# The first attention stage rebuilt: 32-row score tiles, one head per unit, sums by a matrix of ones, projection and norm in the same block

**Profile.** One profiled execution on the slowest core, in us unless ns is written; L12 is line 12 of the kernel. 1 busy time (PEld: TensorE's weight loads), 2 busy tenths in 40 slices (PEclk: granted clock), 3 DMA queues, 4 the chain that ended last, 5 costly groups with the idle time before them and its releaser, 6 DMA issues. The chain is left out here.

```text
span 350.4 us, 6283 instructions; the slowest of 8 cores (344.0 to 350.4 us)
## 1 busy us (share of the span) xinstructions
PE 298.1 (85%) x2208; PEld 257.7 (74%) x2208; DVE 212.8 (61%) x561; ACT 186.8 (53%) x512; POOL 124.8 (36%) x165
## 2 busy tenths in 40 slices
PE   2385999876889999999888999999988987888756
PEld 1284866544879999999677999999977765675445
DVE  4399888737478667676437766667731033778320
ACT  2049988815366555665524656656544241487242
POOL 9208422005373665658207566553400021000000
PEclk9998799995899999999969999999999999999978
DMA  7998840005269599657405725720110000600000
GB/s 195 261 347 309 234 156 4 1 2 182 67 177 308 194 306 345 206 166 242 139 2 156 262 95 176 245 62 0 54 67 2 0 1 0 242 0 2 0 2 15
DMA packets 10800, 45.77 MB, mean 131 GB/s; under 512 B 1169, under 2 KB 2065, under 8 KB 9362
## 3 DMA queue, kind: packets, MB, share of 16 engines
q1 hardware_dynamic: 7746, 30.09, 26.5%
q0 software_dynamic: 2592, 14.68, 13.0%
q10 hardware_dynamic: 432, 0.61, 0.7%
HBM read 45.24 MB, written 0.13 MB: 129 GB/s over the span
## 5 line engine op out<-in xcount | busy, mean ns | idle before, releaser
L1077 ACT ACTIVATE wide_psS<-wide_psS,wide_nmax 128x257 f32<-128x257 f32 x64 | 28.4, 444 | 50.4 <-DVE wide_nmax L1133 50.4
L795 POOL TENSOR_TENSOR wide_qkv<-wide_qkv_full,wide_qkv 128x768 fp32r<-128x768 f32 x22 | 40.0, 1841 | 16.7 <-DMA wide_qkv_full<-in_qkv 14.8
L900 POOL TENSOR_TENSOR wide_v<-wide_v_full,wide_v 128x512 fp32r<-128x512 f32 x16 | 20.5, 1280 | 54.5 <-ACT wide_v L1071 54.5
L512 ACT ACTIVATE gqa_Sm<-gqa_Sm,gqa_nmax 128x256 f32<-128x256 f32 x64 | 31.7, 498 | 3.5 <-DVE gqa_nmax L585 3.4
L989 PE MATMUL wide_psS<-wide_qk 128*128 128x258 f32 x192 | 31.0, 295 | 0.4 <-DVE wide_Pr L1143 0.4
L1012 PE MATMUL wide_psC<-wide_PT,wide_v 128*128 128x256 f32 x192 | 30.8, 296 | 0.0
L1116 DVE SCALAR_TENSOR_TENSOR wide_qk<-wide_psQ,cols,wide_qk 128x512 fp32r<-128x512 f32 x32 | 23.9, 745 | 11.1 <-ACT wide_qk L1064 11.1
L1022 PE MATMUL wide_psO<-wide_wo,wide_ctxT 128*128 128x256 f32 x128 | 30.3, 379 | 0.0
L1133 DVE TENSOR_REDUCE wide_nmax<-wide_psS 128x1 f32<-128x257 f32 x64 | 24.3, 418 | 8.0 <-PE wide_psS L989 8.0
L1064 ACT ACTIVATE wide_qk<-wide_psQ,cols 128x512 fp32r<-128x512 f32 x32 | 22.0, 688 | 13.0 <-PE wide_psQ L952 12.4
L1143 DVE TENSOR_SCALAR wide_Pr<-wide_psS,wide_rec 128x256 f32<-128x256 f32 x64 | 28.0, 480 | 1.1
(11 more groups left out here) (242 smaller groups left out, 721.7 us busy)
## 6 DMA issues: line engine op xcount, KB each, us to landing
wide_qkv_full<-in_qkv SPq DMA_DIRECT2D x16, 768.0 KB, 5.8
wide_qkv<-in_qkv POOLq DMA_DIRECT2D x11, 768.0 KB, 6.4
wide_wo<-in_wo SPq DMA_DIRECT2D x16, 256.0 KB, 4.5
wide_qkv_last<-in_qkv POOLq DMA_DIRECT2D x5, 768.0 KB, 4.8
value_rows<-in_bv SPq DMA_DIRECT2D x2, 1024.0 KB, 16.1
learned_value_rows<-in_bias_v SPq DMA_DIRECT2D x2, 1024.0 KB, 19.0
mlp_w<-in_w_fc SPq DMA_DIRECT2D x2, 1024.0 KB, 12.6
mlp_w<-in_mlp_w SPq DMA_DIRECT2D x2, 1024.0 KB, 6.6
```

Source lines behind the costliest of these rows:

```text
L512: ins = nc.scalar.activation(Sm[:, n % SM, columns], Sm[:, n % SM, columns], ACT.Exp, bias=nmax[:, n % SM, j:j + 1], scale=-1.0, accum_out ...
L795: pool.tensor_tensor(self.qkv[g % self.QKV_RING][:, 1, piece], self.qkv_full[:, g % 2, piece], self.qkv[g % self.QKV_RING][:, 0, piece].bi ...
L1077: nc.scalar.activation(psS[:, n % RING, 0:KS], psS[:, n % RING, 0:KS], ACT.Exp, bias=nmax[:, n % 4:n % 4 + 1], accum_out=sums[:, h % 2, qt ...
```

**Starting point.**

| | before |
|---|---|
| median of 3 runs (lowest to highest) | 351.51 us (350.68 to 352.32) |
| the profiled execution, its own time | 352.3 us |
| its span on the slowest core | 350.4 us |
| spans of the eight cores | 344.0 to 350.4 us |
| busy share of the span: TensorE, VectorE, ScalarE, GpSimd | 85%, 61%, 53%, 36% |
| first score of the first stage | 22.6 us |
| last transposes of the first stage | 70.4 us |
| first statistics of the wide stage's norm | 83.3 us |

**Computes.**

```python
q = hidden_state @ Wq + bq
k = encoder_hidden_state @ Wk + bk
v = encoder_hidden_state @ Wv + bv
q = q.reshape(b, l, KVH, GROUPS, HD).transpose(0, 2, 3, 1, 4)
k = k.reshape(b, s, KVH, HD).transpose(0, 2, 1, 3)
v = v.reshape(b, s, KVH, HD).transpose(0, 2, 1, 3)
scores = jnp.einsum('bkgld,bksd->bkgls', q, k) * scale
scores = scores + encoder_attention_mask[:, :, None, :, :]
attn = jax.nn.softmax(scores, axis=-1)
out = jnp.einsum('bkgls,bksd->bkgld', attn, v)
out = out.transpose(0, 3, 1, 2, 4).reshape(b, l, H)
out = out @ Wo + bo
x = out + hidden_state
mu = jnp.mean(x, axis=-1, keepdims=True)
var = jnp.var(x, axis=-1, keepdims=True)
return (x - mu) * jax.lax.rsqrt(var + EPS) * gamma + beta
```

**Patch.** The stage has 32 units, one head for all 256 queries each. Scores are products over 32 rows of one head's stacked features, on the row tile of that head, so no zeroed columns are needed. The first two groups of heads are projected with copied weight columns, so that they leave the projection already stacked; the other six still go through the selection matrices. ScalarE's exponentials no longer give sums: a product with a matrix of ones, as large as that for the contexts, gives each sum already spread over its features, and VectorE inverts it there. ScalarE copies 20 of the 32 transposed units and VectorE 12 (before, the pieces of 512 columns were 8 and 24). Residual, bias, projection and norm follow in the same block, with bias and residual added by TensorE. The context is split at the start of the stage. The large fill of `Qz` is gone, the selection matrices are loaded later, the wide stage's first weights earlier, and the second layer's value rows are loaded and subtracted in wide1.

```diff

...
+    def scalar(self, act):
+        self.nc.scalar.copy(self.parts[0][:, :].rearrange("p c s -> p (c s)"),
+                            self.cT[:, :].rearrange("p c s -> p (c s)")).then_inc(self.high_ready, 1)
+    def gpsimd(self, pool):
+        pool.wait_ge(self.high_ready, 1)
+        self.nc.gpsimd.tensor_tensor(self.parts[1][:, :].rearrange("p c s -> p (c s)"),
+                                     self.cT[:, :].rearrange("p c s -> p (c s)"),
+                                     self.parts[0][:, :].rearrange("p c s -> p (c s)").bitcast(F32), ALU.subtract
...
+def gqa_attention(k, X, xT, cT, g_w, first_w, sel, g_wo, biases, copies, mask, rows, ident, ones_at, ones, loaded,
+                  load, load_act, prepare, prepare_more, between, context):
...
+    UNITS = KC * HALF
+    SM = 4
+    RECENT = 8
+    k.push()
+    psS = k.ps(f"{name}_psS", [P, 2, BANK])
...
+    JOBS = [("k", 0, J0, "dve", -1), ("q", 0, J1, "dve", -1), ("k", 1, T0, "dve", -1), ("q", 1, T1, "dve", -1),
+            ("v", 0, C0, "dve", -1), ("raw k", 0, J0, "dve", 0), ("raw q", 0, J1, "dve", 1), ("ks", 1, J0, "act", 3),
+            ("qs", 1, J1, "dve", 4), ("raw q", 1, J0, "dve", 6), ("ks", 2, J1, "act", 7), ("qs", 2, J0, "dve", 9),
+            ("ks", 3, J1, "act", 10), ("qs", 3, J0, "act", 12)]
+    FIRST = 5
...
+    def unit(i):
+        return (0, i // J, i % J) if i < HALF else (1, i % G, i // G - J)
+    def slot(i):
+        return i if i < HALF else HALF + (i - HALF) % RECENT
+    def copier(i):
+        return "dve" if i % 8 in (1, 4, 6) else "act"
...
+        def _(pe):
...
+            def score(i):
+                c, g, j = unit(i)
+                n = c * G + g
+                for kind in "kq":
+                    pe.wait_ge(*freed_by(named(kind, n) if n < 2 else named(kind + "s", n // 2)))
+                if i >= 2:
+                    pe.wait_ge(maxed, NT * (i - 1))
+                own = slice(32 * j, 32 * (j + 1))
+                for t in range(NT):
+                    ins = nc.tensor.matmul(psS[:, i % 2, t * S:(t + 1) * S], stacked["q"][own, n, t * P:(t + 1) * P],
+                                           stacked["k"][own, n, :], start=True, stop=True, tile_position=(32 * j, 0))
+                ins.then_inc(scored, 1)
+            def turn(i):
+                if i == 0:
+                    wait_loaded(pe, "ident")
+                if i < 2:
+                    pe.wait_ge(*freed_by(named("q", 1)))
+                else:
+                    engine = copier(i - 2)
+                    copied(pe, engine, i - 2)
+                pe.wait_ge(exped, NT * (i + 1))
+                for st in range(NT):
+                    for t in range(NT):
+                        ins = nc.tensor.transpose(psT[:, i % 2, st * S + t * P:st * S + (t + 1) * P],
+                                                  Sm[:, i % SM, t, st * P:(st + 1) * P], ident)
+                ins.then_inc(turned, 1)
...
+            def context_of(c, j):
+                last = HALF - 1 if c == 0 else HALF + G * (j + 1) - 1
+                for engine in ("act", "dve"):
...
+                for st in range(NT):
+                    for g in range(G):
+                        i = J * g + j if c == 0 else HALF + G * j + g
+                        nc.tensor.matmul(sums_bank(c)[32 * g:32 * g + 32, 0:S], ones_at[:, 32 * j:32 * (j + 1)],
+                                         PT[:, slot(i), st, :], start=(j, st) == (0, 0),
+                                         stop=(j, st) == (J - 1, NT - 1), tile_position=(0, 32 * g))
+                for st in range(NT):
+                    for g in range(G):
+                        i = J * g + j if c == 0 else HALF + G * j + g
+                        ins = nc.tensor.matmul(context_bank(c)[32 * g:32 * g + 32, 0:S], Vpad[:, st, G * c + g, j, :],
+                                               PT[:, slot(i), st, :], start=(j, st) == (0, 0),
+                                               stop=(j, st) == (J - 1, NT - 1), tile_position=(0, 32 * g))
+                if c == 1 or j == J - 1:
+                    ins.then_inc(pv_done, 1)
+            def output(c):
+                for t in range(NT):
+                    if c == 0:
+                        if t == 0:
+                            pe.wait_ge(attended, NT)
+                        nc.tensor.matmul(psC[:, t, 0:D], ones, rows["bo"], start=True, stop=False)
+                        nc.tensor.matmul(psC[:, t, 0:D], ident, X[:, t, :], start=False, stop=False)
+                    else:
+                        pe.wait_ge(attended, NT + t + 1)
+                    ins = nc.tensor.matmul(psC[:, t, 0:D], xT[:, c, t * P:(t + 1) * P], g_wo[:, c, :],
+                                           start=False, stop=(c == KC - 1))
+                    if c == KC - 1:
+                        ins.then_inc(out_done, 1)
+            for job in JOBS[0:4]:
+                make(job)
+            score(0)
+            make(JOBS[4])
+            score(1)
+            for i in range(UNITS + 2):
+                if i + 2 < UNITS:
+                    score(i + 2)
+                if i < UNITS:
+                    turn(i)
+                for job in jobs_at(i):
+                    make(job)
+                if HALF + 1 <= i <= HALF + J:
+                    context_of(0, i - HALF - 1)
+                if i >= HALF + 5 and i % G == 1:
+                    context_of(1, (i - HALF - 5) // G)
+                if i == HALF + 11:
+                    wait_loaded(pe, "out")
+                    output(0)
+            output(1)
...
+        def _(act):
...
+            def exponentials(i):
+                for t in range(NT):
+                    act.wait_ge(maxed, NT * i + t + 1)
+                    nc.scalar.activation(Sm[:, i % SM, t, :], Sm[:, i % SM, t, :], ACT.Exp,
+                                         bias=nmax[:, i % SM, t:t + 1], scale=-1.0).then_inc(exped, 1)
+            def copy_turned(i):
+                act.wait_ge(turned, i + 1)
+                if i >= HALF + RECENT:
+                    act.wait_ge(pv_done, 2 + (i - HALF - RECENT) // G)
+                nc.scalar.copy(PT[:, slot(i)].rearrange("p t q -> p (t q)"), psT[:, i % 2]
+                               ).then_inc(pt_ready["act"], 1)
+            load_act(act)
+            wait_loaded(act, "cT")
+            context.scalar(act)
+            for job in JOBS[0:4]:
+                take(job)
+            for i in range(UNITS + 1):
+                if i < UNITS:
+                    exponentials(i)
+                if i == UNITS:
+                    nc.scalar.activation(unused[:, :], ident[:, 0:1], ACT.Sqrt)
+                if i >= 1 and copier(i - 1) == "act":
+                    copy_turned(i - 1)
+                for job in jobs_at(i - 1)[:max(i, 0)]:
+                    take(job)
+            act.wait_ge(small, 3)
+            nc.scalar.activation(sd[:, :], ve[:, :], ACT.Sqrt).then_inc(sd_ready, 1)
...
+        def _(dve):
...
+            def invert(c, t):
+                dve.wait_ge(pv_done, 1 if c == 0 else 1 + J)
+                q = slice(t * P, (t + 1) * P)
+                nc.vector.reciprocal(R[:, c, q], sums_bank(c)[:, q]).then_inc(R_ready, 1)
+            def attend(c, t):
+                dve.wait_ge(R_ready, c * NT + t + 1)
+                q = slice(t * P, (t + 1) * P)
+                nc.vector.tensor_tensor(xT[:, c, q], context_bank(c)[:, q], R[:, c, q], ALU.mult
...
+                take(job)
+            wait_loaded(dve, "mask")
+            for i in range(UNITS + 2):
+                if i < UNITS:
+                    top(i)
...
+                for job in jobs_at(i - 2)[:max(i - 1, 0)]:
+                    take(job)
+                if HALF + 6 <= i < HALF + 6 + NT:
+                    invert(0, i - HALF - 6)
+                if HALF + 8 <= i < HALF + 8 + NT:
+                    attend(0, i - HALF - 8)
+                if i >= 2 and copier(i - 2) == "dve":
+                    copy_turned(i - 2)
+            for t in range(NT):
+                invert(1, t)
+                attend(1, t)
+            done = [0]
+            def link(ins):
+                done[0] += 1
+                ins.then_inc(small, 1)
+                dve.wait_ge(small, done[0])
+            for t in range(NT):
+                dve.wait_ge(out_done, t + 1)
+                ins = nc.vector.bn_stats(stats[:, t, :], psC[:, t, 0:D])
+            link(ins)
+            for t in range(NT):
+                ins = nc.vector.bn_aggr(mv[:, t, :], stats[:, t, :])
+            link(ins)
+            nc.vector.tensor_scalar(ve[:, :], mv[:, :, 1], 1e-6, None, ALU.add).then_inc(small, 1)
+            for t in range(NT):
+                ins = nc.vector.scalar_tensor_tensor(out=centred[:, t, :], in0=psC[:, t, 0:D], scalar=mv[:, t, 0:1],
+                                                     in1=rows["gamma"], op0=ALU.subtract, op1=ALU.mult)
+            dve.wait_ge(sd_ready, 1)
```

(101 more changed lines are left out.)

236 lines of the change are left out of this document (210 added, 26 removed).

**Forecast.** It took no engine alone as the bound, but three balanced engines handing small pieces to each other. Start 10 + tail 3.5 = 13.5 us off, less about 0.5 us for value rows, gave 338.5 us, range 332 to 345 us.

**After the run.** New time over old: 1.0235, so slower.

The changed kernel took 360.28 us (median of four runs, 359.45 to 374.77) against 351.91 us for the kernel before on the same chip. The ratio is 1.0235 with a 95% interval of 1.0186 to 1.0285, so it is slower by 8.4 us.

The account below looks back on a forecast made before the run.

Parts of the forecast that it names:

- the earlier start: Start of the first stage: first scores at about 11 us, bringing the stretch of scores forward by 9 to 11 us.
- At the same 85% share it stays near 48 us: First stage's main stretch: with TensorE, VectorE and ScalarE as busy a share as before, its length stays near 48 us.
- ScalarE's own terms: First stage's main stretch: ScalarE loses 6 us of sums in 64 exponentials and takes 12 more copies, 7 us.
- The tail, 12.1 to 8.5 us: From the stretch's last step to the wide stage's norm: about 8.5 us for today's 12.1, so 3.5 us saved.
- Less about 0.5 us for value rows: Wide stage: value rows now fetched and subtracted there take about 0.5 us off the saving.
- The other side: Strongest way to slower: context groups block TensorE, late selection matrices stop it, GpSimd holds wide weights; over 13 us, 354 us.
- context groups of 1.7 us: First stage, part of the way to a slower kernel: context products in groups of 1.7 us block TensorE's queue.

**Why the prediction was wrong.**

The prediction was 338.5 us, in a range of 332 to 345 us, with 0.93 for faster. The kernel took 360.3 us and was slower by 8.4 us.

**The main cause.** TensorE's queue became the bound of the first stage. Call the stretch the time from the first scores to the last transposes of its 32 units. On a core that kept the full clock, TensorE was busy 55.2 us of a stretch of 57.4 us, where before (slowest core) it was busy 41.4 of 48.6 us, level with VectorE and ScalarE. With three quarters of the products by ones left out, TensorE's work and the stretch both fell by 4.0 us. On the slowest core the stretch grew by 13.9 us: about 9 us of that is the fuller queue, since five cores at full clock took 57.3 to 57.4 us against 48.2 to 48.9 before, and 5 us came with a wait for the selection matrices and a low clock behind it. This took back the whole gain of the earlier start, and a second loss of 4.8 us in the first wide attention, from the value rows moved there, made the kernel slower. With three quarters of the products by ones left out, scores over all 128 rows and the value rows back in the first stage, together, the kernel took 348.3 us, 12.0 us less than changed and 1.05% (0.66 to 1.44%) less than before; the three alone gave 3.5, 4.6 and 3.7 us.

**The earlier start: right on the slowest core, by some luck.** The prediction said that stacked projections and the loss of the long fill bring the first scores to about 11 us and the stretch forward by 9 to 11 us. On the slowest core the first score moved from 22.6 to 13.4 us, by 9.2 us. It came 2.4 us later than forecast, and that core had been the last to begin before: the median of the eight cores moved from 21.0 to 13.8 us, by about 7 us, under the forecast 9 to 11.

**"At the same 85% share it stays near 48 us": this step failed.** It took the length from what the three engines had in common before, and priced TensorE's change as 7 us for the sums less the old transposes and spreads of sums. Time in TensorE's queue during the stretch, from each instruction's start to the next one's, without idle time, sorts into these sums:

| us | before, core 6 | after, core 1 (full clock) |
|---|---|---|
| sums by ones; before, their transposes and spreads | 1.6 | 6.2 |
| contexts | 8.3 | 6.8 |
| scores | 11.0 | 15.1 |
| transposes | 18.6 | 16.6 |
| projections, values and selection | 1.9 | 7.1 |
| bias, residual, first half of the output projection | 0 | 3.4 |
| together | 41.4 | 55.2 |

Core 6 spent a part of the stretch before at the low clock, which makes its column a little longer than full clock would.

The sums were priced about right. Three things were put at nothing. The projections mostly ran before the first score, and now stand in the stretch. So does a part of the output: 3.4 us, on the slowest core in one piece from 67.41 to 70.78 us. The scores on 32-row tiles hold the queue longer than full ones, and so do their neighbours: with full-height scores TensorE had 5.5 us less work. That makes 55 us of work in TensorE's queue where ScalarE has 42, and then a common share says nothing: the loaded engine sets the length. Full-height scores shortened the stretch by 2.2 us only, after which hand-overs bound again: TensorE then idled 5.5 us of 55.2. ScalarE's own terms came out near: its exponentials with their sums fell by 4.4 us and not 6, its copies grew by 7.0 us.

**The same step, the clock.** Before, every core ran part of the time at the lower clock (mean granted clock 0.83 over 24 to 44 us on seven cores, 0.91 on one), and each took 48.2 to 48.9 us for the stretch, so TensorE's slack seems to have absorbed it. After, three of eight cores ran at the lower clock (0.57 to 0.59 over 24 to 32 us), and took 60.8 to 62.7 us where the other five took 57.3 to 57.4 us. These three had waited 0.6 to 2.5 us for the late selection matrices. The time is that of the slowest core, so the loss of a few cores counts in full. With the matrices loaded early no core waited or fell between 24 and 32 us, but on the core compared the queries' weights took 10.2 us to land instead of 7.0, and the median first score slid from 13.8 to 17.2 us. That kernel took about 1.5 us less, in two runs, so how much of the 8.4 us this wait costs stays open.

**The tail, 12.1 to 8.5 us: right, but a part was given back behind it.** From the last transposes to the first statistics of the wide stage's norm it shrank from 12.2 to 8.9 us, by 3.3 of the 3.5 counted. But before, the wide stage's first keys started 1.2 us ahead of those statistics (82.07 us), and its 2.07 us bias product was through when the norm's transposes were due. Now the keys start with the block, at 84.87 us, the norm's transposes queue behind the bias product, and the way from those statistics to the transposes grew from 2.35 us (83.3 to 85.65 us) to 3.8 us (84.65 to 88.42 us). With the norm's transposes put ahead of the bias product, and the matrices and value rows placed as before, they came 1.5 us earlier after the last transposes of the first stage, and the first head no earlier (one core read).

**"Less about 0.5 us for value rows": the term that was mis-sized.** It measured 4.8 us between the first and the last head of the first wide attention on the slowest core. The subtraction takes 4.6 us of GpSimd's queue at the end of that attention, and the last head's scores wait 2.4 to 2.7 us, on every core, for a small cast behind it. The slowest core lost another 1.5 us to weights that landed late for GpSimd, and 1.3 us at the low clock right behind the wait (granted 0.57). Two cores with neither took 67.4 us for that attention's heads, 2.7 us more than with the rows put back. With the rows loaded and subtracted in the first stage again the kernel took 356.5 us, 3.7 us less, and that attention's heads took 64.7 us on the slowest core of the changed kernel, about as before (65.4) and not 70.2. That run moved the loads and the subtraction together; their shares are read from the timelines.

**The other side, named and under-priced.** The prediction's strongest way to a slower kernel, at 354 us, was close to this: context groups of 1.7 us blocking TensorE, late matrices, and GpSimd's 4.6 us holding the wide stage's weights. All three happened in the main: the groups took 0.89 + 0.97 = 1.86 us, the matrices came 0.6 to 2.5 us late on three cores, and the 4.6 us held a small cast. The kernel took 360.3 us and not 354, and slower was given a chance of 0.03. None of the three had a term of its own in the sum.

Together on core 6: -9.2 for the start, +13.9 for the stretch, -3.3 for the tail, +1.4 behind it, +4.8 in the first wide attention and -0.6 for the rest make +7.0 us.

**What to carry to other kernels.**

When a stage runs with several engines equally loaded, a change that moves work between them must be summed engine by engine over everything that will stand in each queue during the stage, with projections, bias and output products too; the longest sum is the forecast, and the old common share is not. Work on a side queue is free only where nothing waits behind it: look for the small instruction behind the big one (here a cast of 0.3 us behind a subtraction of 4.6 us). And slack that hides a wait or a low clock is spent silently when one engine becomes the bound.

**What was not expected of the hardware.**

- Products on a 32-row tile between full-height ones made both dearer: four transposes held TensorE's queue 0.59 us ahead of a 32-row score and 0.38 us ahead of a full one, and two 32-row scores held it 0.43 us against 0.34 us for two full-height ones, at the same count of columns.
- The low clock after a wait fell on some cores and not on others of one execution: within 24 to 32 us the granted clock was 0.59 on cores 0 and 6 (waits of 0.63 and 2.31 us), 0.57 on core 4, and 1.00 on core 1 with no wait. In the run with full-height scores one core waited 2.16 us and kept its clock, and with the matrices loaded early two cores fell (0.79 over 16 to 24 us) without a wait for them, so the wait does not decide it alone.
- The stretch was the same to 0.1 us on five cores at full clock (57.3 to 57.4 us), and 57.3 us on six cores again in the run with early matrices, although it began 3 us later there. Before, with three engines about equally loaded and part of the time at the low clock, it varied from 48.2 to 48.9 us.
